# The first attention ordered by halves of the queries, with row maxima for each half, and its projection with fewer DMAs on two queues

## Chip, cores and metric

The kernel runs on the 8 cores of one Trainium2 chip. A core computes for itself, with no exchange between cores: cores 2c and 2c+1 both take token sequence c (1024 tokens of 128 features) and each writes one half of its output. The metric is the device time in microseconds of the slowest core, as a median of runs.

## What is computed

```python
x = x + attn_a(layernorm(x))     # 16 heads of 8 elements, bias log(exp(-|p_i - p_j|) + 1e-8)
x = x + ffn(layernorm(x))
x = x + attn_b(layernorm(x))     # 16 heads of 64 elements
x = x + ffn(layernorm(x))

def attn_a(x):                   # B, L, D = 4, 1024, 128; H = 16, Dh = 8
    q, k, v = split(x @ w_qkv)
    attn = softmax(einsum('bhid,bhjd->bhij', q, k) * Dh ** -0.5 + phi_bias(L))
    return einsum('bhij,bhjd->bhid', attn, v) @ w_proj + b_proj
```

## The kernel before

Engines go by the profile's names: PE (TensorE), DVE (VectorE), ACT (ScalarE), POOL (GpSimd), SP (the engine that issues the DMAs); `PEld` is PE's weight load. The program runs in stages: the projection of the first attention (`project_a`), the first attention (`attend_a`), feed-forward, second attention, feed-forward. All engines meet between two stages. The change touches the first two.

**Projection.** DVE normalizes the tokens, PE turns them and multiplies by the weights, and ACT, DVE and POOL split each query and key into three bfloat16 parts, so that bfloat16 products reach the accuracy wanted. SP stores the parts to DRAM (`store`, one DMA for each side and part) and reads them back (`load_parts`) into `aa_q` and `aa_k`, where one element of a head is one partition: an even head lies at partitions 0 to 50, an odd one at 64 to 114. Group 0 of the loads holds the first two pairs of heads and is issued by the projection; group 1, the other six pairs, is issued at the start of `attend_a`. Each group is 12 DMAs. POOL clears the two tensors for the values (`aa_vst` and `wb_big`) meanwhile.

**Attention.** It works on 8 pairs of heads, i, one even and one odd head at a time. For a pair there are three streams:

- *Maxima.* PE multiplies 128 queries with 512 keys for both heads into one of two buffers `psM`, and DVE reduces each buffer to a row maximum: 16 such "maxima" a pair (8 query tiles, two halves of the keys). When all 16 are there, DVE joins the two halves (`most`), POOL splits the result into three bfloat16 parts (`split_max`; for the first pair DVE does it), PE turns them into a `psM` buffer (a "turn"), DVE copies them to `aa_mT`, and SP moves them with two DMAs into three partitions of `aa_q`. There the score matmul subtracts them by itself, as further elements of the product.
- *Scores.* A score matmul of 128 keys with 512 queries goes to one of three buffers `psS`, and ACT takes its exponential into `aa_prob`. POOL multiplies the diagonal block by `aa_near`.
- *Values.* PE multiplies `aa_prob` with the values into `psO`, several score steps later. At a pair's end ACT copies `psO` to `aa_oT`, POOL weighs it, PE adds it up into a `psM` buffer (an "out"), and DVE divides by the sums.

I call a *step* two scores (one for each head) with what PE does beside them: before, 16 steps a pair, for each key block first the one and then the other half of the queries. PE's order is written out by hand: in a step, score, one head's maximum matmul, score, the other head's, then the values of four steps earlier, and at fixed steps a turn or an out. Maxima run ahead of the scores: all 16 of pair 0 and 3 of pair 1 come ahead of the first score, and later each step computes the maximum that is 20 steps ahead. Eight matmuls with no use, `keep_busy`, stand ahead of the first turn, and eight ahead of the first score. A `psM` buffer is used again only when DVE is done with it (`use_done`), and the first score of a pair waits for its maxima's DMAs (`m_loaded`). Behind the maxima of pair 0, SP issues the loads of later stages in `prefetch`: `x`, `wproj`, `bproj` and `perm`, 2.7 MB.

Of the kernel before, what the change touches and what calls it, by code (L numbers as in the profile page):

```python
# [23 lines left out]
P = 128  # L24
# [17 lines left out]
VW = 32  # L42
# [3 lines left out]
A_FIRST = 4  # L46
# [25 lines left out]

def project_a(nc, t, d):


    with ExitStack() as c:
# [26 lines left out]
        def _(sp):  # L103
# [13 lines left out]
            for odd in range(2):  # L117
                row = odd * A_ODD + A_M
                sp.dma_start(t["aa_k"][row:row + 3, odd:HA:2, :], d["a_ones"].unsqueeze(1).broadcast_to([3, HA // 2, L]))\
                  .then_inc(consts, 16)  # L120
# [105 lines left out]
        def _(act):  # L226
# [520 lines left out]
def attend_a(nc, t, d):  # L747
# [9 lines left out]
    AHEAD = 4  # L757
    EARLY = 3
    LAST = NT - 1 - AHEAD // 2
    TURN = LAST + 1  # L760
    OUT = 3
    SPLIT = 6
    SPARE = 8

    def events(i):

        out = []
        for kb in range(NT):
            ahead = 1 if kb <= LAST else 2
            if i + ahead < NPAIR:  # L770
                out += [(kb, "max", j) for j in range(2)]
            if kb == TURN and i + 1 < NPAIR:
                out.append((kb, "turn", 0))
            if i == 0 and EARLY + kb < AHEAD:
                out.append((kb, "late", EARLY + kb))
            if kb == OUT and i > 0:
                out.append((kb, "out", 0))
        return out


    first = 2 * NT + 1 + EARLY
    start = {0: first}
    for n in range(NPAIR):
        start[n + 1] = start[n] + len(events(n))

    def use(i, kb, kind, tile=0):

        r = start[i] + events(i).index((kb, kind, tile))
        return r, r % 2

    def use_of_turn(p):
        return (2 * NT, 0) if p == 0 else use(p - 1, TURN, "turn")

    with ExitStack() as c:
        def sb(n, s, dt): return c.enter_context(nc.sbuf_tensor(n, s, dt))
        def ps(n, s, dt): return c.enter_context(nc.psum_tensor(n, s, dt))

        q, k, near = t["aa_q"], t["aa_k"], t["aa_near"]
        prob = sb("aa_prob", [P, 4, 2, L], F32)
        vst = t["aa_vst"]  # L800
        mx = sb("aa_mx", [P, 2, 2, NT], F32)
        most = sb("aa_most", [P, 2 * NT], F32)
        mrest = sb("aa_mrest", [P, 2 * NT], F32)
        mparts = sb("aa_mparts", [P, P], BF16)
        mT = sb("aa_mT", [3 * 2 * NT, P], BF16)
# [8 lines left out]
         m_zeroed, oT_copied, oT_ready, inverted, o_split, o_last) = (t["sems_a"][n] for n in A_SEMS[:15])  # L814

# [10 lines left out]
        def split_max(queue, engine, p):  # L826

            by_head = mparts[:, 0:6 * NT].rearrange("p (h s t) -> p h s t", h=2, s=3)
            parts = [by_head[:, :, part, :] for part in range(3)]
            whole, rest = (x[:].rearrange("p (h t) -> p h t", h=2) for x in (most, mrest))  # L830
            queue.wait_ge(m_split, 5 * p + 1)
            engine.tensor_copy(parts[0], whole).then_inc(m_split, 1)
            queue.wait_ge(m_split, 5 * p + 2)
            engine.tensor_tensor(rest, whole, parts[0], ALU.subtract).then_inc(m_split, 1)
            queue.wait_ge(m_split, 5 * p + 3)
            engine.tensor_copy(parts[1], rest).then_inc(m_split, 1)
            queue.wait_ge(m_split, 5 * p + 4)
            engine.tensor_tensor(parts[2], rest, parts[1], ALU.subtract).then_inc(m_split, 1)

# [3 lines left out]
        def _(sp):  # L843
# [6 lines left out]
            for p in range(NPAIR):  # L850

                sp.wait_ge(use_done, use_of_turn(p)[0] + 1)
                for h in range(2):
                    row = h * A_ODD + A_M
                    to = q[row:row + 3, p * 2 + h, :].rearrange("r (i e) -> r i e", e=P)
                    sp.dma_start(to, mT[h * 3 * NT:(h + 1) * 3 * NT, :]).then_inc(m_loaded, 16)

                sp.wait_ge(m_loaded, 32 * p + 32)
                prefetch(sp, t, d, p)

        @block.gpsimd
        def _(pool):
            null_values(nc, pool, t)

            def pair(i):
                for kb in range(NT):

                    pool.wait_ge(exp_done, (i * NT + kb) * 4 + 2 + 2 * (kb // (NT // 2)))
                    p = prob[:, kb % 4, :, kb * P:(kb + 1) * P]
                    nc.gpsimd.tensor_tensor(p, p, near[:, kb, :].unsqueeze(1).broadcast_to([P, 2, P]), ALU.mult)\  # L870
                      .then_inc(near_done, 1)
                    if kb == 1 and i > 0:

                        pool.wait_ge(oT_copied, i)
                        nc.gpsimd.tensor_tensor(oT[:], oT[:], t["aa_back"][:], ALU.mult).then_inc(oT_ready, 1)
                    if kb == 3:
                        spread_null_values(nc, t, i)
                    if kb == LAST and i + 1 < NPAIR:
                        pool.wait_ge(use_ready, use_of_turn(i)[0] + 1)
                        split_max(pool, nc.gpsimd, i + 1)  # L880
                    if kb == SPLIT and 0 < i < NPAIR - 1:
                        pool.wait_ge(use_done, use(i, OUT, "out")[0] + 1)
                        for n, (op, args) in enumerate(split_steps(i - 1)):
                            op(nc.gpsimd, *args).then_inc(o_split, 1)
                            pool.wait_ge(o_split, (i - 1) * 2 + n + 1)

            pool.wait_ge(consts, 16 * A_CONSTS)
            for i in range(NPAIR):
                pair(i)

        @block.scalar
        def _(act):
            nc.scalar.activation(warm[:], t["identf"][:, 0:1], ACT.Exp)

            def take_out(i):

                act.wait_ge(pv_done, i * NT + NT)
                if i > 0:

                    act.wait_ge(use_ready, use(i, OUT, "out")[0] + 1)  # L900
                nc.scalar.activation(oT[:], psO[:], ACT.Copy).then_inc(oT_copied, 1)  # L901

            def pair(i):
                for kb in range(NT):
# [1321 lines left out]
```

## Time and profile before

| | us |
|---|---|
| median of 3 runs (622.47 to 623.84) | 623.0 |
| profiled execution, its own time | 623.83 |
| its span, slowest core (core 5) | 621.9 |
| spans of the other cores | 618.4 to 620.4 |
| projection, until SP starts on the attention | 28.5 |
| first score of the attention to its last, core 5 | 55.0 to 230.3 |

A profile is one execution. Its span is the time from the first to the last instruction of a core, and the execution's own time lies 1.9 us above. Times below are microseconds from the span's start unless ns is written. A busy PE isn't one at its peak, and an idle engine costs nothing unless others wait for it.

### The profile page before, as it was taken

The page shows a single profiled execution, that of the slowest core. Times are in us where ns is not written, and L with a number is a line of the kernel's source. Part 1 is how long each engine was busy: PE and PEld are TensorE (multiplying, and loading weights), DVE is VectorE, ACT ScalarE, POOL GpSimd, SP SyncE. Part 2 cuts the span into 40 slices and gives each one's busy share as a digit, 9 for nine tenths or more (in the row PEclk, how much of TensorE's full clock was granted, in tenths as well). Part 3 has the DMA queues.
Part 4 walks back from the last instruction along what each step waited for, and adds up shares of the span by engine and source line. Part 5 has one row for each costly group of instructions (what it writes and reads, how often), then busy time and mean ns, then how long its engine had stood idle before and what let it go on. Part 6 is the DMA issues. An engine that isn't in the chain of part 4 may idle for free. (4 is left out here: it accounts for less than half of the span.)

```text
span 621.9 us, 15742 instructions; the slowest of 8 cores (618.4 to 621.9 us)
## 1 busy us (share of the span) xinstructions
PE 528.5 (85%) x6254; PEld 323.4 (52%) x6254; DVE 466.1 (75%) x845; ACT 418.9 (67%) x823; POOL 293.5 (47%) x381
## 2 busy tenths in 40 slices
PE   3258998998998897686967999998979999999865
PEld 2102232332233233453435798897448788889844
DVE  4597889897898302674997799985997689896374
ACT  2502788796787881544774689899777388989551
POOL 4120554553555551350872466664772266656172
PEclk9655799997899997896996799999989699999997
DMA  4494201000000005602355100000255100000710
GB/s 117 153 136 115 107 7 38 2 2 3 2 1 8 3 1 189 218 2 40 62 107 103 19 4 4 3 4 18 50 107 111 19 4 3 3 6 4 227 45 18
DMA packets 28282, 32.02 MB, mean 51 GB/s; under 512 B 6317, under 2 KB 23863, under 8 KB 27455
## 3 DMA queue, kind: packets, MB, share of 16 engines
q1 hardware_dynamic: 28209, 31.01, 20.3%
q8 instruction: 51, 0.84, 0.5%
q14 instruction: 22, 0.18, 0.1%
HBM read 21.63 MB, written 1.84 MB: 38 GB/s over the span
## 5 line engine op out<-in xcount | busy, mean ns | idle before, releaser
L912 ACT ACTIVATE aa_prob<-aa_psS 128x512 f32<-128x512 f32 x256 | 139.6, 596 | 59.4 <-PE aa_psS L1027 57.6
L930 DVE TENSOR_REDUCE aa_mx<-aa_psM 128x2 f32<-128x1024 f32 x128 | 148.8, 1218 | 19.5 <-PE aa_psM L1034 18.6
L1781 ACT ACTIVATE tb_hi<-b_psS 128x512 f16<-128x512 f32 x144 | 87.9, 610 | 31.1 <-PE b_psS L1677 25.8
L1833 POOL TENSOR_TENSOR tb_lo<-tb_full,tb_hi 128x512 f16<-128x512 f32 x64 | 73.9, 1157 | 71.2 <-ACT tb_full L1781 70.6
L1338 DVE TENSOR_REDUCE tb_nm<-b_psM 128x1 f32<-128x512 f32 (+7 forms) x128 | 92.1, 752 | 12.0 <-PE b_psM L1315 10.5
L1034 PE MATMUL aa_psM<-aa_k,aa_q 48*128 48x512 bf16 x256 | 79.0, 439 | 23.7 <-DVE aa_mx L930 12.2
L870 POOL TENSOR_TENSOR aa_prob<-aa_prob,aa_near 128x256 f32<-128x256 f32 x64 | 46.7, 730 | 96.3 <-ACT aa_prob L912 96.2
L1676 PE MATMUL b_psS<-tb_qa,tb_ka 128*128 128x128 f16 x576 | 90.1, 223 | 2.3 <-DMA tb_qb<-tb_turned 0.6
L1677 PE MATMUL b_psS<-tb_qb,tb_kb 94*128 94x128 f16 x576 | 89.7, 223 | 0.0
L1781 ACT ACTIVATE tb_full<-b_psS 128x512 f32<-128x512 f32 x144 | 87.9, 611 | 0.0
L1027 PE MATMUL aa_psS<-aa_q,aa_k 51*128 51x512 bf16 x256 | 83.2, 404 | 3.5 <-DMA aa_q<-aa_mT 3.4
L1854 DVE TENSOR_TENSOR tb_lo<-tb_full,tb_hi 128x512 f16<-128x512 f32 x80 | 56.1, 701 | 17.6 <-ACT tb_full L1781 17.0
L1711 PE MATMUL b_psO<-tb_v,tb_hi 128*128 128x65 f16 x576 | 66.5, 194 | 0.9 <-POOL tb_lo L1833 0.9
L1713 PE MATMUL b_psO<-tb_v,tb_lo 128*128 128x65 f16 x576 | 66.7, 194 | 0.0
L1712 PE MATMUL b_psO<-tb_v,tb_hi 128*128 128x64 f16 x576 | 66.4, 192 | 0.0
L1676 PEld LDWEIGHTS b_psS<-tb_qa,tb_ka 128*128 128x128 f16 x576 | 56.0, 100 | 5.6 <-ACT tb_full L1781 3.4
L1677 PEld LDWEIGHTS b_psS<-tb_qb,tb_kb 94*128 94x128 f16 x576 | 57.4, 100 | 0.0
L1313 PE MATMUL b_psM<-tb_kc,tb_qb 91*128 91x512 f16 x192 | 53.9, 355 | 3.6 <-DVE tb_nm L1338 1.5
L1711 PEld LDWEIGHTS b_psO<-tb_v,tb_hi 128*128 128x128 f16 x576 | 54.2, 98 | 4.5 <-ACT tb_full L1781 1.0
L1712 PEld LDWEIGHTS b_psO<-tb_v,tb_hi 128*128 128x128 f16 x576 | 53.0, 98 | 0.8 <-issue 0.3
L1713 PEld LDWEIGHTS b_psO<-tb_v,tb_lo 128*128 128x128 f16 x576 | 53.0, 97 | 0.0
L1091 PE MATMUL aa_psO<-aa_prob,aa_vst 128*32 128x256 f32 (+1 forms) x576 | 43.8, 389 | 1.3 <-ACT aa_oT L901 1.3
(259 smaller groups left out, 1065.4 us busy)
## 6 DMA issues: line engine op xcount, KB each, us to landing
tw<-in_tw_dram SPq DMA_DIRECT2D x2, 2048.0 KB, 13.4
perm<-in_perm_dram SPq DMA_DIRECT2D x1, 2048.0 KB, 11.6
tb_kb<-tb_ka SPq DMA_DIRECT2D x8, 256.0 KB, 4.6
tb_ka<-tb_ka SPq DMA_DIRECT2D x8, 256.0 KB, 3.9
tb_qa<-in_tw_dram SPq DMA_DIRECT2D x1, 2048.0 KB, 9.9
tb_ka<-in_tw_dram SPq DMA_DIRECT2D x1, 2048.0 KB, 16.9
parts<-pa_parts SPq DMA_DIRECT2D x6, 256.0 KB, 2.5
tb_qb<-tb_qa SPq DMA_DIRECT2D x6, 256.0 KB, 3.4
```

The source lines that it names most:

```text
L912: nc.scalar.activation(prob[:, kb % 4, h, half * 512:half * 512 + 512], psS[(at * 4 + 2 * half + h) % 3][:], ACT.Exp).then_inc(exp_done, 1)
L930: v.tensor_reduce(mx[:, tile % 2, :, tile // 2], psM[which][:].rearrange("p (h q) -> p h q", h=2), AX.X, ALU.max, negate=True).then_inc(us ...
L1027: mm.matmul(psS[at % 3][:], head(k, rows[h], i * 2 + h, kb * P, (kb + 1) * P), head(q, rows[h], i * 2 + h, half * 512, half * 512 + 512), ...
L1034: return mm.matmul(psM[which][:, h * 512:h * 512 + 512], head(q, qk_rows[h], p * 2 + h, qb * P, (qb + 1) * P), head(k, qk_rows[h], p * 2 + ...
L1338: ins = v.tensor_reduce(nm[:, q:q + 1], M[:, col:col + (q + 1) * P], AX.X, ALU.max, negate=True)
L1676: m.matmul(out, row("ka", P, n, *keys), row("qa", P, n, *queries), start=True, stop=False)
L1677: ins = m.matmul(out, row("kb", B_ROWS, n, *keys), row("qb", B_ROWS, n, *queries), start=False, stop=(q != kb))
L1711: m.matmul(out, hi[:, r, cols], v1, start=False, stop=False, skip_group_check=True)
L1712: m.matmul(out[:, 0:DB], hi[:, r, cols], v2, start=False, stop=False, skip_group_check=True)
L1713: ins = m.matmul(out, lo[:, r, cols], v1, start=False, stop=(q == kb), skip_group_check=True)
L1781: a.activation(to[:, r, :], psS[(par + u) % 2][:], ACT.Exp).then_inc(s["exp_done"], 1)
L1833: p.tensor_tensor(lo[:, r, :], full[:, r, :], hi[:, r, :], ALU.subtract).then_inc(s["lo_pool"], 1)
```

## The change

The attention's steps are put in another order: all 8 key blocks for the first half of a pair's queries, then all 8 for the second half. Step g is step `g % 16` of pair `g // 16`, and its half is `g % 16 // 8`. Maxima are needed for one half at a time, so there are 16 turns G instead of 8, each for 8 maxima, with 3 KB per DMA instead of 6. A score waits for the maxima of its own half. Eleven maxima stand ahead of the first turn and two behind it; in step g PE and DVE work on maximum u = g + 13. Three steps lie between a turn and the half that uses it (before, two between it and its pair). POOL does every split. The values of the first step of a pair are put off by one step, to be issued together with those of the second.

In the projection, one DMA stores both sides of a part. Group 0 holds only the first pair, and group 1 the other seven; six loads of group 0 are issued by SP and six by ACT, two ahead of each of its last three copies. `aa_q` and `aa_k` hold the even and the odd head of a pair at one place, so that a load writes consecutive bytes of a partition. POOL clears the second tensor for the values only after the normalization.

```diff
-A_FIRST = 4
+A_FIRST = 1
...
-def load_parts(sp, t, d, group, part):
-
-    first, last = ((0, A_FIRST), (A_FIRST, HA))[group]
+def load_parts(engine, t, d, group, part, odds=(0, 1)):
+
+    pairs = (slice(0, A_FIRST), slice(A_FIRST, HA // 2))[group]
     at, count = A_RUNS[part]
     for side, n in enumerate(("aa_q", "aa_k")):
-        for odd in range(2):
+        for odd in odds:
             src = d["parts"][side, 3 - count:3] if side else d["parts"][side, 0:count]
-            src = src.rearrange("s (e h) q -> (s e) h q", e=DA)[:, first + odd:last:2, :]
+            src = src.rearrange("s (e j o) q -> (s e) o j q", e=DA, o=2)[:, odd, pairs, :]
             row = odd * A_ODD + at * DA
-            sp.dma_start(t[n][row:row + count * DA, first + odd:last:2, :], src)\
-              .then_inc(t["sems_a"][f"loaded{group}"], 16)
+            engine.dma_start(t[n][row:row + count * DA, pairs, :], src).then_inc(t["sems_a"][f"loaded{group}"], 16)

...
             def store(part):
-                for side in range(2):
-                    sp.dma_start(d["parts"][side, 2 - part if side else part], parts[:, side, part])\
-                      .then_inc(s[f"stored{part}"], 16)
+                to = d["parts"].rearrange("a b p l -> p (a b) l")[:, part:6 - part:5 - 2 * part, :]
+                sp.dma_start(to, parts[:, :, part]).then_inc(s[f"stored{part}"], 16)

             sp.wait_ge(s["part1"], 4)
             store(0)
@@ -134,8 +132,8 @@
             sp.wait_ge(s["part3k"], 2)
             store(2)
             for part in range(3):
-                sp.wait_ge(s[f"stored{part}"], 32)
-                load_parts(sp, t, d, 0, part)
+                sp.wait_ge(s[f"stored{part}"], 16)
+                load_parts(sp, t, d, 0, part, (0,))

...
-            for eight in range(2):
-                nc.gpsimd.memset(t["aa_vst"][eight], 0.0).then_inc(s["v_zeroed"], 1)
+            nc.gpsimd.memset(t["aa_vst"][0], 0.0).then_inc(s["v_zeroed"], 1)
+            pool.wait_ge(s["xn_ready"], 2)
+            nc.gpsimd.memset(t["aa_vst"][1], 0.0).then_inc(s["v_zeroed"], 1)
...
+                    if (side, eight) != (0, 0):
+                        part = 2 * side + eight - 1
+                        act.wait_ge(s[f"stored{part}"], 16)
+                        load_parts(a, t, d, 0, part, (1,))
                     a.activation(t["aa_vst"][eight][:, :, :, side, 2 * VG:3 * VG], v_a[:, :, eight * 8:eight * 8 + 8], ACT.Copy)
...
+    KB = NT
+    STEPS = 2 * KB
+    TOTAL = NPAIR * STEPS
+    LEAD = 13
+    FIRST_TURN = 10
+    TURN = 4
+    OUT = 7
+    LAG = 4
+    RING = 8
+    SPLIT = 9
+    NULLS_AT = 7
     SPARE = 8

...
+    def events(g):
+
+        i, at = divmod(g, STEPS)
+        out = [("max", g + LEAD)] if g + LEAD < TOTAL else []
+        if (g + TURN) % KB == 0 and 0 < (g + TURN) // KB < 2 * NPAIR:
+            out.append(("turn", (g + TURN) // KB))
+        if at == OUT and i > 0:
+            out.append(("out", i - 1))
         return out

-
-    first = 2 * NT + 1 + EARLY
...
+
+            for e in ahead:
+                if e[0] == "max":
+                    free_for(e[1])
+                    max_score(e[1], 0)
+                    max_score(e[1], 1).then_inc(use_ready, 1)
+                else:
+                    pe.wait_ge(consts, 16 * A_CONSTS)
+                    if SPARE:
+                        keep_busy(psS[0][:], 0, SPARE)
+                    other(e)
             if SPARE:
                 keep_busy(psS[1][:], 1, SPARE)
-            for i in range(NPAIR):
-                pair(i)
-            for kb in range(NT - 2, NT):
-                for part in range(2):
-                    values(NPAIR - 1, kb, part)
-            turn_out(NPAIR - 1, start[NPAIR], start[NPAIR] % 2)
...
+                    if u < TOTAL:
+                        if h == 0:
+                            free_for(u)
+                        ins = max_score(u, 1 - h)
+                        if h:
+                            ins.then_inc(use_ready, 1)
+                    elif SPARE and u not in (TOTAL, TOTAL + 1, TOTAL + 2):
+                        if h == 0 and u == TOTAL + 3:
+                            pe.wait_ge(use_done, last - 1)
+                        keep_busy(psM[last % 2][:, (1 - h) * 512:(2 - h) * 512], 1 - h)
+                if g >= LAG and (g < STEPS or g % STEPS != LAG):
+                    if g >= STEPS and g % STEPS == LAG + 1:
+                        values(g - LAG - 1)
+                    values(g - LAG)
+                for e in events(g):
+                    other(e)
+            for g in range(TOTAL - LAG, TOTAL):
+                values(g)
+            turn_out(NPAIR - 1)

@@ -2052,8 +2042,8 @@
                                (sb(c, "aa_vst", [P, 4096], F32)[:], big[:])]
                 t["aa_back"] = sb(c, "aa_back", [P, 512], F32)
                 t["aa_pick"] = sb(c, "aa_pick", [P, 4 * VG], F32)
```

SP's queue at the start of the attention before, from the last two loads of group 1 on (`parts` are the split queries and keys in DRAM, `aa_mT` the maxima on their way into `aa_q`):

```order
L69 DMA aa_q<-parts 24x6x1024 x2
L69 DMA aa_k<-parts 24x6x1024 x2
L856 DMA aa_q<-aa_mT 3x8x128 [waits aa_use_done]
L856 DMA aa_q<-aa_mT 3x8x128
L2015 DMA x<-in_x_dram 128x8x128 [waits aa_m_loaded]
L2022 DMA wproj<-in_wproj_dram 128x128
L2022 DMA bproj<-in_bproj_dram 128x128
L2019 DMA perm<-in_perm_dram 128x8192
```

The same place after:

```order
L69 DMA aa_q<-parts 24x7x1024 x2
L69 DMA aa_k<-parts 24x7x1024 x2
L849 DMA aa_q<-aa_mT 3x4x128 [waits aa_use_done]
L849 DMA aa_q<-aa_mT 3x4x128
L2005 DMA x<-in_x_dram 128x8x128 [waits aa_m_loaded]
L2012 DMA wproj<-in_wproj_dram 128x128
L2012 DMA bproj<-in_bproj_dram 128x128
L2009 DMA perm<-in_perm_dram 128x8192
L849 DMA aa_q<-aa_mT 3x4x128 [waits aa_use_done]
L849 DMA aa_q<-aa_mT 3x4x128
```

The pair's loads grew from six head pairs to seven (`24x6x1024` to `24x7x1024`), the maxima come in two transfers, and the second of them stands behind `perm`.

DVE's order over one pair in the middle before, from one turn's copy to the next (`aa_most` is the join, `aa_rsum` and `o` belong to an out):

```order
L947 COPY aa_mT<-aa_psM 48x128 [waits aa_m_loaded,aa_use_ready]
L930 TENSOR_REDUCE aa_mx<-aa_psM 128x2 [waits aa_use_ready] x10
L953 RECIPROCAL aa_rsum<-aa_psM 128x16 [waits aa_use_ready]
L957 TENSOR_TENSOR o<-aa_psM,aa_rsum 128x8x8 [waits aa_inverted]
L957 TENSOR_TENSOR o<-aa_psM,aa_rsum 128x8x8
L930 TENSOR_REDUCE aa_mx<-aa_psM 128x2 [waits aa_use_ready,aa_use_done]
L930 TENSOR_REDUCE aa_mx<-aa_psM 128x2 [waits aa_use_ready] x3
L938 TENSOR_TENSOR aa_most<-aa_mx 128x16 [waits aa_m_split,aa_use_done]
L930 TENSOR_REDUCE aa_mx<-aa_psM 128x2 [waits aa_m_split,aa_use_ready]
L930 TENSOR_REDUCE aa_mx<-aa_psM 128x2 [waits aa_use_ready]
L947 COPY aa_mT<-aa_psM 48x128 [waits aa_m_loaded,aa_use_ready]
```

DVE after, from a turn's copy over the out to the join ahead of the turn after next:

```order
L958 COPY aa_mT<-aa_psM 24x128 [waits aa_m_loaded,aa_use_ready]
L939 TENSOR_REDUCE aa_mx<-aa_psM 128x2 [waits aa_use_ready] x3
L964 RECIPROCAL aa_rsum<-aa_psM 128x16 [waits aa_use_ready]
L968 TENSOR_TENSOR o<-aa_psM,aa_rsum 128x2x4x8 [waits aa_inverted]
L968 TENSOR_TENSOR o<-aa_psM,aa_rsum 128x2x4x8
L939 TENSOR_REDUCE aa_mx<-aa_psM 128x2 [waits aa_use_ready,aa_use_done]
L939 TENSOR_REDUCE aa_mx<-aa_psM 128x2 [waits aa_use_ready] x2
L950 TENSOR_TENSOR aa_most<-aa_mx 128x8 [waits aa_m_split,aa_use_done]
L939 TENSOR_REDUCE aa_mx<-aa_psM 128x2 [waits aa_use_ready] x2
L958 COPY aa_mT<-aa_psM 24x128 [waits aa_m_loaded,aa_use_ready]
L939 TENSOR_REDUCE aa_mx<-aa_psM 128x2 [waits aa_use_ready] x6
L950 TENSOR_TENSOR aa_most<-aa_mx 128x8 [waits aa_m_split,aa_use_done]
```

A join and a copy of `aa_mT` now come after every 8 reductions instead of every 16; the out stands where it stood.

## Rows read from the trace of the kernel before

**Rows 1.** Granted clock and span by core: us, mean granted clock.

```profile
core 0: 620.4 us, clock 0.906
...
core 5: 621.9 us, clock 0.904
```

**Rows 2.** Busy time by stretch, core 5: length, then PE, PEld, DVE, ACT, POOL, PEclk, DMA, GB/s.

```profile
80.00:105.00 25.00, 22.56 (x257) 7.03 (x250) 22.68 (x24) 20.79 (x40) 12.92 (x18) 1.00 0.07 17
```

**Rows 3.** Timeline of the projection: start, length, engine, line, what; POOL and SP queue.

```profile
4.39 3.51 POOL L219 MEMSET wb_big<- 128x4096 f32 x1
...
18.13 3.86 SPq L126 DMA_DIRECT2D parts<-pa_parts  x6
...
22.03 0.96 SPq L69 DMA_DIRECT2D aa_q<-parts  x2
...
26.76 0.89 SPq L69 DMA_DIRECT2D aa_k<-parts  x2
...
28.49 0.34 SPq L845 DMA_DIRECT2D null_diag<-in_b_diag_dram  x1
```

**Rows 4.** One line of DVE in the projection: ns shortest/median/longest, first and last start.

```profile
L158 DVE TENSOR_SCALAR pa_var<-pa_mv x2: 169/1047/1925, 6.0 to 8.4; 128x4 f32<-128x4 f32 x2
```

**Rows 5.** Timeline of the attention's start: PE, SP queue and ACT; idle time before in brackets.

```profile
30.01 1.04 PE L1034 MATMUL aa_psM<-aa_k,aa_q 48*128 48x512 bf16 x4 [11.26 <-DMA aa_k<-parts]
...
51.24 1.63 SPq L856 DMA_DIRECT2D aa_q<-aa_mT  x2
...
54.05 0.41 SPq L2015 DMA_DIRECT2D x<-in_x_dram  x1
...
56.74 0.43 SPq L2019 DMA_DIRECT2D perm<-in_perm_dram  x1
56.90 0.60 ACT L912 ACTIVATE aa_prob<-aa_psS 128x512 f32<-128x512 f32 x1 [26.90 <-PE aa_psS L1027]
```

**Rows 6.** Busy time while group 1 is loaded, core 5; columns as in group 2.

```profile
30.50:51.50 21.00, 13.24 (x45) 2.83 (x41) 19.28 (x22) 0.00 (x0) 3.19 (x2) 0.50 0.81 131
```

**Rows 7.** DMA issues: count, KB each, median us from issue to landing.

```profile
perm<-in_perm_dram SPq DMA_DIRECT2D x1, 2048.0 KB, 11.6
...
wb_big<-in_wq_dram SPq DMA_DIRECT2D x1, 512.0 KB, 17.2
```

**Rows 8.** Timeline of PE: a step of pair 0, and the first scores of pairs 2 and 3.

```profile
69.81 0.39 PE L1027 MATMUL aa_psS<-aa_q,aa_k 51*128 51x512 bf16 x1
...
102.21 0.39 PE L1027 MATMUL aa_psS<-aa_q,aa_k 51*128 51x512 bf16 x1 [0.54 <-DMA aa_q<-aa_mT]
...
123.61 0.39 PE L1027 MATMUL aa_psS<-aa_q,aa_k 51*128 51x512 bf16 x1 [0.54 <-DMA aa_q<-aa_mT]
```

**Rows 9.** Timeline of DVE and ACT in pair 2, from its out to its turn.

```profile
112.70 0.26 DVE L953 RECIPROCAL aa_rsum<-aa_psM 128x16 f32<-128x16 f32 x1 [0.28 <-PE aa_psM L1071]
...
113.38 4.62 DVE L930 TENSOR_REDUCE aa_mx<-aa_psM 128x2 f32<-128x1024 f32 x4
118.03 0.24 DVE L938 TENSOR_TENSOR aa_most<-aa_mx 128x16 f32<-128x16 f32 x1
118.38 2.36 DVE L930 TENSOR_REDUCE aa_mx<-aa_psM 128x2 f32<-128x1024 f32 x2
120.65 0.21 DVE L947 COPY aa_mT<-aa_psM 48x128 bf16<-48x128 bf16 x1
121.47 2.36 DVE L930 TENSOR_REDUCE aa_mx<-aa_psM 128x2 f32<-128x1024 f32 x2 [0.61 <-PE aa_psM L1034]
...
113.02 6.63 ACT L912 ACTIVATE aa_prob<-aa_psS 128x512 f32<-128x512 f32 x12 [1.03 <-PE aa_psS L1027]
```

**Rows 10.** The score matmuls of core 6: ns shortest/median/longest, first and last start.

```profile
L1027 PE MATMUL aa_psS<-aa_q,aa_k x256: 377/386/631, 54.8 to 226.7; 51*128 51x512 bf16 x128
```

**Rows 11.** The same line of core 5.

```profile
L1027 PE MATMUL aa_psS<-aa_q,aa_k x256: 377/386/631, 55.0 to 230.3; 51*128 51x512 bf16 x128
```

**Rows 12.** Busy time by stretch in pair 4, core 5; columns as in group 2.

```profile
144.00:148.00 4.00, 3.77 (x28) 0.52 (x24) 2.44 (x3) 2.26 (x5) 1.45 (x2) 0.50 0.01 2
```

More of the change, by code:

```diff
@@ L756, in attend_a, with nears, has_near @@
     NPAIR = HA // 2
[L757 to L762, printed above, removed]
-    SPARE = 8
[L765 to L777, printed above, removed]
-        return out
-    first = 2 * NT + 1 + EARLY
[L782 to L792, printed above, removed]
+    KB = NT
[9 more added lines that the diff above has]
+    NULLS_AT = 7
+    SPARE = 8
+    def events(g):
[5 more added lines that the diff above has]
+            out.append(("out", i - 1))
+        return out
+    ahead = [("max", u) for u in range(FIRST_TURN + 1)] + [("turn", 0)] + [("max", u) for u in range(FIRST_TURN + 1, LEAD)]
+    uses = ahead + [e for g in range(TOTAL) for e in events(g)] + [("out", NPAIR - 1)]
+    number = {e: r for r, e in enumerate(uses)}
+    def nears(g):
+        i, at = divmod(g, STEPS)
+        half, kb = divmod(at, KB)
+        return i * NT + (min(kb, NT // 2 - 1) + 1 if half == 0 else max(kb, NT // 2 - 1) + 1)
+    def has_near(g):
+        half, kb = divmod(g % STEPS, KB)
+        return kb // (NT // 2) == half
     with ExitStack() as c:
@@ L824, in split_steps @@
             return (copy, (hi, o)), (minus, (lo, o, hi))
[L826 to L838, printed above, removed]
         block = c.enter_context(nc.Block())
@@ L861, in _ @@
         @block.gpsimd
         def _(pool):
-            null_values(nc, pool, t)
[L865 to L885, printed above, removed]
@@ new lines, in _, with split_max @@
+            g_ = nc.gpsimd
+            def split_max(G):
+                by_head = mparts[:, 0:3 * NT].rearrange("p (h s t) -> p h s t", h=2, s=3)
+                parts = [by_head[:, :, part, :] for part in range(3)]
+                whole, rest = (x[:].rearrange("p (h t) -> p h t", h=2) for x in (most, mrest))
+                if G == 0:
+                    pool.wait_ge(m_zeroed, 1)
+                else:
+                    pool.wait_ge(use_ready, number["turn", G - 1] + 1)
+                pool.wait_ge(m_split, 5 * G + 1)
+                g_.tensor_copy(parts[0], whole).then_inc(m_split, 1)
+                pool.wait_ge(m_split, 5 * G + 2)
+                g_.tensor_tensor(rest, whole, parts[0], ALU.subtract).then_inc(m_split, 1)
+                pool.wait_ge(m_split, 5 * G + 3)
+                g_.tensor_copy(parts[1], rest).then_inc(m_split, 1)
+                pool.wait_ge(m_split, 5 * G + 4)
+                g_.tensor_tensor(parts[2], rest, parts[1], ALU.subtract).then_inc(m_split, 1)
@@ L887, in _ @@
+            split_max(0)
+            null_values(nc, pool, t)
             pool.wait_ge(consts, 16 * A_CONSTS)
-            for i in range(NPAIR):
-                pair(i)
+            for g in range(TOTAL):
+                step(g)
         @block.scalar
@@ new lines, in other @@
+            def other(e):
+                kind, which = e
+                if kind == "turn":
+                    turn_max(which)
+                elif kind == "out":
+                    turn_out(which)
+            for e in ahead:
+                if e[0] == "max":
+                    free_for(e[1])
+                    max_score(e[1], 0)
+                    max_score(e[1], 1).then_inc(use_ready, 1)
+                else:
+                    pe.wait_ge(consts, 16 * A_CONSTS)
+                    if SPARE:
+                        keep_busy(psS[0][:], 0, SPARE)
+                    other(e)
@@ L1139, in _ @@
             if SPARE:
                 keep_busy(psS[1][:], 1, SPARE)
[L1141 to L1146 removed]
+            last = number["out", NPAIR - 1]
+            for g in range(TOTAL):
+                u = g + LEAD
+                for h in range(2):
+                    score(g, h)
+                    if u < TOTAL:
[12 more added lines that the diff above has]
+                    values(g - LAG)
+                for e in events(g):
+                    other(e)
```

313 lines of the change are left out of this document (138 added, 175 removed).

## Prediction

> **What bounds the kernel now.** I read the spans of the cores first. Core 5 is the slowest with 621.9 us, the next one has 620.4 [rows 1]. The profiled execution took 623.83 us, 0.8 above the median of 623.0; I sum against the profile and apply the difference to the median. The busy time by stretch shows an attention in which three engines are nearly full at once: of 25 us PE works 22.56, DVE 22.68, ACT 20.79 [rows 2]. So a wait removed on one of them is worth only what the next one leaves. I therefore follow the stage through three places: the way to the first exponential, the steps of pair 0, and one pair of the middle.
>
> The first maximum starts at 30.01, after PE waited 11.26 us for the loads of group 0; the first exponential comes at 56.90 [rows 5], 26.9 us later, and ACT idles all that time. In the middle a pair takes 123.61 - 102.21 = 21.40 us, and PE waits 0.54 us for the DMA of the maxima at each of those two starts [rows 8]. ACT needs 6.63 us for 12 exponentials, so a step without waits takes 1.11 us, 17.7 a pair [rows 9]; the other 3.7 us are the turn, the out and waits around them.
>
> **DVE is what limits a pair.** Four reductions take 4.62 us and two take 2.36, that is 1.13 us from one to the next, the last of a run 1.23. From the start of four reductions to the start of the two behind the join are 5.00 us, so the join costs 5.00 - 4 x 1.13 = 0.48. From the turn's copy to the next reduction are 121.47 - 120.65 = 0.82 (0.61 of it idle: the next maximum shares its buffer with the one just reduced, and PE can start it only then). A turn thus costs DVE 1.30. An out costs 0.28 of waiting, 113.38 - 112.70 = 0.68 of work and 0.10 for the longer last reduction, 1.06 [rows 9]. Over a pair before: 16 x 1.13 + 1.30 + 1.06 = 20.4, and 1.0 of waits on PE makes the 21.40.
>
> **The change, part by part.**
>
> *Projection.* DVE's small variance instruction took 1925 ns, its twin 169 ns [rows 4]; the long one, from 6.0, ended with POOL's clearing of the second tensor (4.39 + 3.51 = 7.90) [rows 3]. With the clearing moved, 1.76 us go there. What follows needs the second half's statistics too, so I take 0.8, between 0 and 1.76. The clearing now lies over three small DVE instructions ahead of the splitting of queries and keys, and can hold them: I take back 0.3. That is the place where a rule speaks against the edit. The Trainium skill (SBUF — State Buffer, Who interferes with whom) says that DVE and GpSimd share a port pair as an exclusive lock, and whichever issues first blocks the other for the whole instruction. The 1925 ns agree; by the rule alone up to the whole 3.5 us of the moved clearing could fall on DVE again, most of it while DVE waits for ACT anyway.
>
> SP's six stores take 3.86 us and its 12 loads run from 22.03 to 27.65 [rows 3]. After, three stores take about 1.9, and each queue issues six loads. The last part is stored no earlier, so the end moves less than the count of issues: the six end at 18.13 + 3.86 = 21.99, two issues of 0.64 fewer in the way make the third store start at 20.7; landed 3 us later (as the maxima: 51.24 to 54.05 [rows 5]), 23.7, two loads of 0.47 each on ACT, a copy, 25.3; less 0.5 from above 24.8. Six loads at SP's 0.48 behind the first parts' leave SP at the attention at about 26 instead of 28.49. ACT issues no DMA in this trace; bounded by 0.4 to 1.2 us each on SP, its six make -0.5 to +4 us. I take 1.9 us earlier (26.6) as the value, and 27.6 for the first maximum, as group 0 halves.
>
> *To the first score.* Six maxima fewer stand ahead of it, 6 x 1.13 = 6.8; POOL's split lies under `keep_busy`. On the engines alone the first exponential would come 26.9 - 6.8 = 20.1 us after the first maximum, at 47.7. But the maxima's two DMAs are the last in SP's queue behind group 1. Before, group 1 and the null values, 2.75 MB, ran at 131 GB/s in 30.5 to 51.5 [rows 6], to about 51; the maxima were issued at 51.24, just behind it, and had landed at 54.05 [rows 5]. After, group 1 starts 1.9 earlier and carries 0.39 MB more, 3.0 us at that rate: it ends at 52.1, while the maxima are issued at about 43. That a transfer waits for those ahead of it in the queue shows where 512 KB, issued behind 4 MB, took 17.2 us, when 2 MB alone took 11.6 [rows 7]. So the first score comes at 52.2 and the first exponential at 52.9, 4.0 us earlier than now and not 9.2.
>
> *Pair 0.* Step 8 started at 69.81, 12.9 us after the first exponential [rows 8, 5]. One extra maximum in the first two steps goes (1.1), a turn comes in (0.3): 65.0. But step 8 now needs the second turn, whose DMAs stand behind `perm`. From the landing of the first maxima to that of `perm` were 56.74 + 11.6 - 54.05 = 14.3 us [rows 5, 7]. So step 8 starts at 52.2 + 14.3 + 0.1 = 66.6, 3.2 earlier than before.
>
> *The steps after.* DVE then has 107 maxima to go instead of 100, for it is 13 ahead and not 20. Its sum is 107 x 1.13 + 13 turns x 1.30 + 6 outs x 1.06 = 120.9 + 16.9 + 6.4 = 144.2. PE has less: 1.11 a step and about 1 for an out and 0.2 for a turn. The maxima land 2.75 us after the copy (120.86 to 123.61) [rows 8, 9]. The next reduction starts at 121.47, PE's step about 0.4 later at 121.9, and two more steps of 1.11 lie ahead of the half's first score: it needs them at 124.1, 3.2 after the copy, and nothing waits there. Behind the last maximum come 12 steps at 1.11, an out and two small waits, 15.1. The last score starts at 66.6 + 144.2 + 15.1 = 225.9. Core 6 has it at 226.7 now, core 5 at 230.3 [rows 10, 11]. The difference is a lower granted clock: 0.50 in 144 to 148 [rows 12], just after a pair's start.
>
> Sum: on a core without such a stretch -0.8 us. Core 5 would win 4.4 if both of its stretches at 1.2 GHz went, but then another core with 620.4 is the slowest, so at most 0.8 + 1.5 = 2.3. I take half of that 1.5: **-1.6 us, 621.4**.
>
> **Rivals.**
>
> *The first maxima don't wait for group 1* (to 614.3). Near the end of group 1 not all DMA engines are busy (share 0.81 [rows 6]), and the small transfer might use free ones. First exponential at 47.7, step 8 at 59.5, 7.1 us better; halfway 618. The row of 17.2 us speaks against it. The Trainium skill (DMA: Bandwidth & Descriptors, Queues, rings and completion order) has descriptors consumed in ring order on each DMA engine, but a copy split over up to 16 rings, not always all. The first would keep my gate, the second loosen it.
>
> *The second turn of a pair is free* (619.1). If DVE stays at 21.40 a pair instead of 16 x 1.13 + 2 x 1.30 + 1.06 = 21.74, because it only fills idle time, 107/16 x 0.34 = 2.3 us come back. Against it: DVE runs without a break from the out to the turn.
>
> *The maxima of a half land late* (slower, 626). They have 0.4 us to spare. If the two DMAs take over 3.2 us from the copy, PE stops at each of 13 half starts, and DVE with it; at 3.5 us, 0.35 each, that is +4.6. Against it: each DMA carries half.
>
> *More stretches at half clock* (slower, 624.6). Twice as many halts could let the clock fall twice as often. Core 5 lost 3.6 us by two such stretches, 1.8 each. One more of them in the slowest core, 1.8, instead of one less, is +3.2 on my value. For my view: each halt is shorter, since none waits for a DMA.
>
> **Chances.** My case 0.40 (own range 619.8 to 623.0), first maxima early 0.21, second turn free 0.12, late landing 0.13, half clock 0.14. This kernel's runs tell 0.2% from no change, 1.25 us: faster is below 621.75. Faster: 0.23 of my case and 0.31 of the two better ones, 0.54. Slower: 0.12 and 0.11, 0.23. Same: 0.23. The range takes in halfway to the best rival's bound and the slower ones: 615.5 to 626.0.
>
> **What would show it.** Right: first maximum near 27.6, first exponential near 53 with PE waiting for `aa_mT`'s DMA and DVE idle for about 7 us before it; step 8 near 66.6 behind the same DMA; pairs of about 21.7 us with DVE hardly idle; no wait for that DMA at later halves. Wrong: a first exponential before 50, pairs under 21.3, or a wait for the DMA at each half.

## Result: 0.8% slower, and the profile after

The changed kernel takes 628.4 us, the median of 4 runs (627.16 to 629.73), against 622.9 before (with a fourth run to the three of the table): 5.5 us more, a ratio of 1.0077 with a 95% interval of 1.0059 to 1.0095. The profiled execution took 627.67 us, 3.84 more than that of before. 621.4 was forecast, with a range of 615.5 to 626.0.

The slowest core is now core 1 (span and mean granted clock by core; [rows 1] before):

```profile
core 1: 625.9 us, clock 0.899
...
core 7: 619.3 us, clock 0.908
```

The way to the first score comes first, from timelines of core 1 (start, length, engine, line, what; in brackets the idle time before and what ended it). They answer to [rows 3, 5, 8].

```profile
26.05 0.32 SPq L837 DMA_DIRECT2D null_diag<-in_b_diag_dram  x1
26.70 1.03 PE L1035 MATMUL aa_psM<-aa_k,aa_q 48*128 48x512 bf16 x4 [8.71 <-DMA aa_k<-parts]
...
42.40 1.64 SPq L849 DMA_DIRECT2D aa_q<-aa_mT  x2
...
54.65 0.40 SPq L2005 DMA_DIRECT2D x<-in_x_dram  x1
54.77 0.58 PE L1027 MATMUL aa_psS<-aa_q,aa_k 51*128 51x512 bf16 x1 [8.26 <-DMA aa_q<-aa_mT]
...
67.94 0.49 PE L1027 MATMUL aa_psS<-aa_q,aa_k 51*128 51x512 bf16 x1
```

The first maximum moved from 30.0 to 26.7. The maxima are issued at 42.40 and not at 51.24, but land only at 54.65, and PE stands 8.26 us for them. Step 8, at 67.94, is 1.9 us earlier than before. So the attention entered its steady part ahead. The score matmuls of core 1 (ns shortest/median/longest, first and last start; [rows 10, 11]) show where it ended:

```profile
L1027 PE MATMUL aa_psS<-aa_q,aa_k x256: 377/386/631, 54.8 to 234.8; 51*128 51x512 bf16 x128
```

The last score is at 234.8; core 5 before had 230.3, and core 6, which had no stretch at half clock, 226.7. What follows the last score is as long as it was (625.9 - 234.8 = 391.1, before 621.9 - 230.3 = 391.6). The loss thus lies between step 8 and the last score. Three stretches of 3.4 us in pair 2 show it (length, busy time of PE, PEld, DVE, ACT, POOL, granted clock, DMA share, GB/s):

```profile
102.30:105.70 3.40, 3.40 (x60) 1.47 (x52) 3.37 (x4) 3.32 (x8) 2.27 (x4) 1.00 0.47 137
105.74:109.15 3.41, 2.11 (x23) 0.68 (x21) 2.80 (x5) 2.79 (x6) 3.02 (x8) 1.00 0.00 0
109.15:112.56 3.41, 3.41 (x42) 1.47 (x35) 2.09 (x2) 1.44 (x3) 2.73 (x1) 0.50 0.04 9
```

PE is full, then busy for 2.11 of 3.41 us, and then the granted clock is 0.50, its lower level of 1.2 GHz, for 3.41 us. What PE did there (steps 4 and 5 of the pair):

```profile
105.82 0.39 PE L1027 MATMUL aa_psS<-aa_q,aa_k 51*128 51x512 bf16 x1
...
106.05 0.38 PE L1027 MATMUL aa_psS<-aa_q,aa_k 51*128 51x512 bf16 x1
107.22 0.22 PE L1056 MATMUL aa_psM<-identb,aa_mparts 128*128 128x128 bf16 x1 [0.80 <-POOL aa_mparts L876]
...
108.26 0.39 PE L1035 MATMUL aa_psM<-aa_k,aa_q 48*128 48x512 bf16 x2 [0.51 <-DVE aa_mx L939]
...
108.80 1.65 PE L1089 MATMUL aa_psO<-aa_prob,aa_vst 128*32 128x256 f32 x20
110.38 0.60 PE L1027 MATMUL aa_psS<-aa_q,aa_k 51*128 51x512 bf16 x1
```

Step 4 has a turn but no values, since the change puts those off to step 5. So nothing stands between the second score (106.05) and the turn (107.22), which waits 0.80 us for POOL's split; 0.51 us follow while DVE frees a buffer. I call these 1.3 us the halt. The same halt stands in step 4 of pairs 1 to 6 (in pair 7, where no maximum is left, only a first piece of 0.96). From pair 1 on, every stretch at half clock begins in step 5 or 6, behind such a halt: 3 on cores 3, 4 and 7, 4 on cores 5 and 6, and 5 on cores 0, 1 and 2, by the granted clock. None begins behind the other turn of a pair, in step 12, where PE has values to do ahead of it and waits 0.15 and then 0.51 us. Before, four cores had no stretch, three had one and core 5 two, one of them 6.8 us long; all of these begin in step 14 or 15. A pair with such a stretch and one without, core 1, same columns as above:

```profile
101.37:124.69 23.32, 21.36 (x239) 7.59 (x236) 19.91 (x24) 17.97 (x34) 12.21 (x21) 0.93 0.09 26
147.94:169.72 21.78, 19.83 (x238) 7.07 (x235) 19.80 (x24) 17.96 (x34) 12.21 (x21) 1.00 0.01 2
```

A stretch costs 23.32 - 21.78 = 1.54 us. Five are 7.7 us. From step 8 to the last score core 1 takes 234.77 - 67.94 = 166.8 us; less 7.7 are 159.1, where 159.3 (144.2 + 15.1) was forecast.

The experiments ran on three other chips, where the granted clock of some cores stood at 0.81 for long stretches, in the kernel before too, so that its runs take 629 us and more there: each ratio below is to the kernel before on the same chip, and rows of the attention are read on cores without such a stretch.

### The profile page after: what moved, and what is told of

Read it like the earlier page. It is cut to its first block and busy times, and to the rows that moved or that the text cites. A ratio compares the mean times of both kernels' runs of the same rounds, so it can differ in the third digit from the quotient of the medians.

```text
span 625.9 us, 16210 instructions; the slowest of 8 cores (619.3 to 625.9 us)
## 1 busy us (share of the span) xinstructions
PE 532.1 (85%) x6378; PEld 330.7 (53%) x6378; DVE 466.8 (75%) x857; ACT 419.8 (67%) x823; POOL 300.2 (48%) x417
## 5 line engine op out<-in xcount | busy, mean ns | idle before, releaser
L1027 PE MATMUL aa_psS<-aa_q,aa_k 51*128 51x512 bf16 x256 | 85.4, 411 | 8.3 <-DMA aa_q<-aa_mT 8.3
L885 POOL TENSOR_TENSOR aa_prob<-aa_prob,aa_near 128x256 f32<-128x256 f32 x64 | 46.8, 731 | 50.6 <-ACT aa_prob L927 50.6
```

The source lines that it names most:

```text
L1027: mm.matmul(psS[n % 3][:], head(k, rows[h], i * 2 + h, kb * P, (kb + 1) * P), head(q, rows[h], i * 2 + h, half * 512, half * 512 + 512), s ...
```

## Experiments

Theory A: PE's halt in step 4 lets the clock fall. Theory B: the clock falls because DVE's slower pace leaves PE less to do, wherever it halts. A second question is what holds the first maxima's DMAs: theory C, the loads ahead of them in SP's queue, as forecast; rival D, busy DMA engines, whatever the queue.

| kernel | ratio to before [95%] | stretches at half clock a core, pairs 1 to 6 | pair without one | first score | last score |
|---|---|---|---|---|---|
| changed, first chip | 1.008 [1.006, 1.010] | 3 to 5 | 21.79 | 50.4 to 55.3 | 228.3 to 234.8 |
| changed, again | 1.001 [0.997, 1.005] | 4 to 5 | 21.79 | 51.1 to 54.4 | 231.2 to 235.6 |
| values not put off | 0.983 [0.974, 0.993] | 0 | 21.37 | 52.7 to 54.9 | 222.5 to 225.2 |
| the same again | 0.989 [0.982, 0.996] | 0 | 21.37 | 50.5 to 55.1 | 220.9 to 225.1 |
| matmuls in step 4 | 0.998 [0.990, 1.007] | 0 | 21.79 | 50.7 to 54.8 | 223.7 to 229.7 |
| matmuls in step 9 | 1.010 [1.004, 1.016] | 5 to 6 | 22.25 | 50.7 to 55.5 | 235.6 to 239.2 |
| before, values put off | 1.000 [0.992, 1.007] | 0 to 2 | 21.42 to 21.50 | 54.1 to 55.6 | 226.6 to 229.5 |
| group 1 on ACT | 1.005 [0.999, 1.012] | 4 to 5 | 21.79 | 51.1 to 53.5 | 230.1 to 234.8 |
| all loads on ACT | 0.991 [0.983, 0.998] | 0 | 21.36 | 50.6 to 52.2 | 220.1 to 222.6 |
| three groups | 0.996 [0.990, 1.001] | 0 | 21.36 | 53.5 to 56.2 | 223.2 to 226.1 |
| loads and perm on ACT | one run, 627.7 us | 0 | 21.36 | 53.0 to 54.7 | 221.9 to 225.1 |
| pair by pair | 0.973 [0.963, 0.983] | 0 | 21.37 | 43.8 to 46.1 | 213.8 to 217.9 |

(A stretch of 6.8 us counts as two, one of 10.2 as three; times in us. Times in the expectations are those of the first chip; on the others the ratios answer to them.)

**Values not put off.**

```diff
-                if g >= LAG and (g < STEPS or g % STEPS != LAG):
-                    if g >= STEPS and g % STEPS == LAG + 1:
-                        values(g - LAG - 1)
+                if g >= LAG:
                     values(g - LAG)
```

> The changed kernel, with the values of a pair's first step issued in step 4 again, ahead of the turn, and not put off to step 5. Theory A (PE's halt at step 4, where nothing stands between the second score and the turn that waits 0.79 us for the split, lets the clock fall): the stretches at half clock in pairs 1 to 6, now 3 to 5 on each core, go to 0 or 1, a pair takes 21.8 to 22.1 us (the values may wait 0.3 for the copy of psO), the last score comes at 225 to 229 and the time is 621.5 to 624. Theory B (DVE's slower pace lets the clock fall, wherever PE halts): 3 to 5 stretches a core stay, time 627 to 630.

Steps 4 and 5 of pair 2, PE, core 0:

```profile
102.24 0.38 PE L1027 MATMUL aa_psS<-aa_q,aa_k 51*128 51x512 bf16 x1
103.04 0.64 PE L1089 MATMUL aa_psO<-aa_prob,aa_vst 128*32 128x256 f32 x8 [0.42 <-ACT aa_oT L918]
103.62 0.23 PE L1056 MATMUL aa_psM<-identb,aa_mparts 128*128 128x128 bf16 x1
...
104.46 0.39 PE L1035 MATMUL aa_psM<-aa_k,aa_q 48*128 48x512 bf16 x2 [0.29 <-DVE aa_mx L939]
```

The values wait 0.42 us for ACT's copy of `psO`, then fill the time of the split, and the turn waits for nothing. All eight cores hold the full clock from pair 1 on (core 0, 135 us of the attention):

```profile
75.00:210.00 135.00, 126.11 (x1488) 44.46 (x1488) 124.02 (x144) 114.49 (x212) 77.73 (x129) 1.00 0.03 8
```

The last score comes at 222.5 to 225.2, ahead of both kernels. The clock does what A says, and B falls here. But a pair takes 21.37 and not A's 21.8 to 22.1, and the last score comes ahead of A's 225 to 229, so putting off cost something besides the clock. DVE shows it, first the reductions behind a turn in the changed kernel (core 3), then most of a pair in this one (core 0):

```profile
129.62 1.23 DVE L939 TENSOR_REDUCE aa_mx<-aa_psM 128x2 f32<-128x1024 f32 x1 [0.61 <-PE aa_psM L1035]
131.16 2.36 DVE L939 TENSOR_REDUCE aa_mx<-aa_psM 128x2 f32<-128x1024 f32 x2 [0.32 <-PE aa_psM L1035]
```

```profile
97.19 4.61 DVE L939 TENSOR_REDUCE aa_mx<-aa_psM 128x2 f32<-128x1024 f32 x4
101.83 0.30 DVE L950 TENSOR_TENSOR aa_most<-aa_mx 128x8 f32<-128x8 f32 x1
102.06 2.34 DVE L939 TENSOR_REDUCE aa_mx<-aa_psM 128x2 f32<-128x1024 f32 x2
104.32 0.20 DVE L958 COPY aa_mT<-aa_psM 24x128 bf16<-24x128 bf16 x1
105.13 3.49 DVE L939 TENSOR_REDUCE aa_mx<-aa_psM 128x2 f32<-128x1024 f32 x3 [0.61 <-PE aa_psM L1035]
...
109.59 3.49 DVE L939 TENSOR_REDUCE aa_mx<-aa_psM 128x2 f32<-128x1024 f32 x3
113.12 0.17 DVE L950 TENSOR_TENSOR aa_most<-aa_mx 128x8 f32<-128x8 f32 x1
113.20 2.35 DVE L939 TENSOR_REDUCE aa_mx<-aa_psM 128x2 f32<-128x1024 f32 x2
```

With two steps' values in step 5 PE comes late with the next maximum, and from 129.62 to 131.16 are 1.54 us where 1.13 is usual: 0.41 a pair. In this kernel the three reductions behind the turn, from 105.13, follow each other without a gap.

A repetition, timed beside the changed kernel:

> The changed kernel with the values not put off, timed again beside the changed kernel on one chip. Theory A: no stretch at half clock in pairs 1 to 6, 4 to 7 us (0.6 to 1.1%) below the changed kernel and 0 to 0.6% below the kernel before. Theory B: within 1 us of the changed kernel.

> The changed kernel as it is, on the chip of these runs: 3 to 6 stretches at half clock a core, all from step 5 of a pair, and 0.6 to 1.0% above the kernel before.

0.989 against 1.001: 1.2% apart, a little more than the first expectation's 0.6 to 1.1%, and again no stretch in pairs 1 to 6 against 4 to 5 a core. The changed kernel isn't slower than before there by a measurable amount, where the second expectation had 0.6 to 1.0%: that part missed.

**Matmuls of no use in step 4, and as a control in step 9.** The second run has 9 in the place of 4.

```diff
+                if g >= STEPS and g % STEPS == 4:
+                    pe.wait_ge(exp_done, 2 * g)
+                    keep_busy(psS[(2 * g + 2) % 3][:], 0, 3)
                 for e in events(g):
```

> The changed kernel, with three matmuls of no use (0.65 us together) in step 4 of each pair but the first, between the second score and the turn; the values stay put off. Theory A: the halt of 0.79 is filled to 0.15, the stretches at half clock go to 0 or 1 a core, pairs take 21.8, time 621.5 to 624. Theory B: a pair still takes 21.8 and DVE is as busy, PE has 3% more to do in a pair; no fewer than 2 stretches a core, time 626 to 630.

> The same three matmuls in step 9 of each pair but the first, where PE has no long halt; the control for the run with them in step 4. Theory A: the halt at step 4 is as it was, 3 to 5 stretches a core stay, and the matmuls cost 0 to 0.6 us a pair, time 628 to 633. Theory B: the number of stretches falls as in the run with them in step 4, time equal to that run within 1.5 us.

Step 4, PE, with the matmuls there (core 2), and its granted clock over 135 us:

```profile
103.10 0.82 PE L1050 MATMUL aa_psS<-aa_k,aa_q 48*128 48x512 bf16 x3
104.05 0.22 PE L1056 MATMUL aa_psM<-identb,aa_mparts 128*128 128x128 bf16 x1
...
105.09 0.39 PE L1035 MATMUL aa_psM<-aa_k,aa_q 48*128 48x512 bf16 x2 [0.51 <-DVE aa_mx L939]
```

```profile
75.00:210.00 135.00, 127.24 (x1478) 44.92 (x1474) 123.09 (x142) 111.96 (x207) 75.71 (x125) 1.00 0.03 8
```

With the matmuls in step 9 (core 4) the halt is back, and so is the fall:

```profile
106.04 0.22 PE L1056 MATMUL aa_psM<-identb,aa_mparts 128*128 128x128 bf16 x1 [0.79 <-POOL aa_mparts L876]
```

```profile
103.60:107.01 3.41, 2.18 (x22) 0.72 (x22) 3.38 (x5) 3.28 (x7) 2.65 (x8) 1.00 0.00 0
107.01:110.42 3.41, 3.34 (x27) 1.22 (x27) 1.36 (x3) 0.79 (x2) 3.41 (x2) 0.52 0.04 9
...
75.00:210.00 135.00, 124.69 (x1358) 44.49 (x1350) 112.73 (x132) 101.76 (x188) 70.90 (x115) 0.92 0.03 8
```

The same work in the same pair keeps the clock up in one place and not in the other, so B falls. In step 4 the second piece of the halt, 0.51 us, is still there, and no stretch follows it: what had to be filled was the first. The pair stays at 21.79, as it must if the 0.41 comes from the doubled values. The ratio of that run, 0.998, decides nothing, as its interval holds 1; what decides is the granted clock of cores 2, 3, 6 and 7. In step 9 there are even more stretches, 5 to 6 a core, than the 3 to 5 that were expected.

**The kernel before with the values put off.**

```diff
-                            if kb >= 2:
+                            if i > 0 and kb == 2:
+                                for part in range(2 if n // 2 else 0):
+                                    values(i, 0, part)
+                            elif kb >= 2:
                                 values(i, kb - 2, n // 2)
```

> The kernel before, with one thing of the change alone: the values of a pair's first key block and first half (step 4's) are put off to step 5. No turn stands in step 4 here. Theory A with the turn as a necessary part (values put off and a turn that waits for the split at the same step): 0 to 1 stretches at half clock a core as before, pairs 21.4 to 21.8, time up by 0 to 2 us. If putting the values off is enough by itself: 2 to 5 stretches a core, time up by 3 to 7 us.

Six cores have a stretch and two have none; two of the six have one of 6.8 us, the others one of 3.4. That is a little more than before and far from the changed kernel, and all of them begin where those of before did, in step 14 or 15, none behind the step without values. Where no turn stands behind that step, PE goes on at once, and on core 5 the clock stays at 1.00 (123.36 of 135 us busy). So putting off isn't enough by itself; that it takes the turn at the same step agrees with this and with the matmuls in step 4, but the turn was not moved alone. On core 5 PE's wait for the copy of `psO` (2.6 us over the 135 us before) is gone here too, but its wait for the maxima's DMA grew from 2.4 to 4.3 us, and the time is the same.

**Group 1 on ACT, then the null values too.**

```diff
-            for part in range(3):
-                load_parts(sp, t, d, 1, part)
...
             nc.scalar.activation(warm[:], t["identf"][:, 0:1], ACT.Exp)
+            for part in range(3):
+                load_parts(nc.scalar, t, d, 1, part)
```

> The changed kernel, with the 12 loads of group 1 issued by ACT at its start of the attention and not by SP; the maxima's DMAs then have no large load ahead of them in SP's queue. Theory C (the first score waits for those loads because its maxima stand behind them in one queue): the maxima land 3 us after their issue at 42.4, the first exponential comes at 47 to 49 instead of 51 to 56, step 8 comes 4 to 7 us earlier, and the time is 622 to 624.5, with the stretches at half clock as they are. Rival D (the 16 DMA engines are busy, whatever the queue): the maxima land at 50 to 55 as now, time 627.5 to 630.

> The changed kernel with the values not put off, and with the three loads of the null values and group 1 issued by ACT: then nothing large stands ahead of the first maxima in SP's queue. With group 1 alone on ACT the maxima still landed at 51 to 52, 3 us behind the 384 KB of null values that had stayed ahead of them. Theory C (the queue): the maxima land 3 to 4 us after their issue at 42, the first exponential comes at 47 to 48, PE then waits at step 3 for group 1 until 52 to 55, step 8 comes at 62 to 64 against 66.1 with the values not put off alone; 2 to 4 us off the time. Rival D (the DMA engines are full while group 1 runs, whatever the queue): the maxima land at 49 or later, step 8 at 65 to 67, no gain.

SP's queue in each, core 0: the maxima's issue, and the next instruction, which waits for their landing.

```profile
42.09 1.63 SPq L847 DMA_DIRECT2D aa_q<-aa_mT  x2
51.70 0.41 SPq L2005 DMA_DIRECT2D x<-in_x_dram  x1
```

```profile
41.74 1.68 SPq L844 DMA_DIRECT2D aa_q<-aa_mT  x2
50.49 0.41 SPq L2003 DMA_DIRECT2D x<-in_x_dram  x1
```

After the first run I took the 384 KB of null values, still ahead in SP's queue, for the cause. With those gone too, the maxima land 8.75 us after their issue, in a queue that holds nothing else. C falls. D isn't shown as it was worded either: the DMA engines were not full all that time (core 0; the DMA share is the last number but one).

```profile
42.00:46.00 4.00, 3.85 (x12) 1.04 (x7) 2.36 (x2) 0.00 (x0) 0.00 (x0) 0.50 0.80 168
46.00:50.00 4.00, 0.00 (x0) 0.00 (x0) 0.00 (x0) 0.00 (x0) 0.00 (x0) 0.50 0.48 112
```

The maxima's first packet moved at 48.19, 6.45 us after the issue.

**Three groups, and perm behind them.** Both kernels have the loads on ACT; the first also has pair 1 as a group of its own.

> As the run with all loads on ACT, but with group 1 cut in two (pair 1 first, then pairs 2 to 7), and perm, 2 MB, issued by ACT behind them, so that neither the maxima of the second half nor step 3 wait for a large load. Theory C: first exponential at 47 to 48, no wait at step 3, step 8 at 59 to 61, last score at 215 to 218, 5 to 7 us less than with the values not put off alone. Rival D: first exponential after 49, step 8 after 63, less than 3 us of gain.

> As the run with all loads on ACT, with perm behind group 1 on ACT as well, group 1 whole. If perm on SP's queue delays the second half's maxima, step 8 comes earlier than in that run by up to 3 us; if step 3's wait for group 1 sets it, by less than 0.5.

The first missed theory C's numbers: with perm's 2 MB on ACT's queue as well the first score came later, not earlier, at 53.0 to 56.2 in the two kernels against 50.6 to 52.2. The second missed both of its cases, for step 8 came later too, at 65.4 to 68.4 against 63.5 to 66.1. More traffic in the other queue delays the maxima; that is D's side.

**Pair by pair.**

```diff
-                if half == 0:
+                if half == 0 and p + 2 < NPAIR:
+                    for part in range(3):
+                        load_parts(sp, t, d, p + 2, part)
+                elif half == 1:
                     prefetch(sp, t, d, p)
...
-PREFETCH = {0: ("x", "wproj", "bproj", "perm"), 1: ("gw1",
+PREFETCH = {0: (), 1: ("x", "wproj", "bproj"), 2: ("gw1",
...
+            3: ("w1", "tb1", "b1", "w2"), 4: ("perm0",), 5: ("perm1",), 7: ("perm3",),
```

> The changed kernel with the values not put off, and the loads cut up so that none of them runs while the first maxima move: pair 1 alone is loaded at the attention's start, pair p + 2 behind the maxima of pair p, x, wproj and bproj a pair later, and perm in four parts in pairs 4 to 7. With the loads on another queue the maxima's first packet still moved only as group 1 ended, so rival D (busy DMA engines, whatever the queue) is now the theory. If it holds: the maxima land 3 us after their issue at 42, the first exponential comes at 47 to 48, step 8 at 59 to 63, the last score at 215 to 220, and the time is 4 to 8 us below that of the run with the values not put off. If not, first exponential after 50 and less than 2 us of gain.

This kernel has the values not put off as well, a group of loads for each pair, and perm in four parts. SP's queue, core 0; then the stretches around the maxima and the score matmuls:

```profile
42.71 1.62 SPq L849 DMA_DIRECT2D aa_q<-aa_mT  x2
45.43 0.61 SPq L69 DMA_DIRECT2D aa_q<-parts  x2
```

```profile
38.00:42.00 4.00, 3.81 (x10) 1.17 (x10) 2.40 (x3) 0.00 (x0) 3.41 (x4) 0.50 0.00 0
42.00:46.00 4.00, 4.00 (x15) 1.60 (x16) 2.57 (x3) 0.00 (x0) 0.00 (x0) 0.50 0.01 2
```

```profile
L1030 PE MATMUL aa_psS<-aa_q,aa_k x256: 377/386/631, 45.5 to 215.8; 51*128 51x512 bf16 x128
```

All is on SP's queue again, but the DMA engines are idle (share 0.00 from 38 to 42) when the maxima come: they land 2.7 us after the issue (2.70 to 2.73 on the eight cores), step 8 starts at 57.2 to 60.2, and the last score at 213.8 to 217.9. The ratio of 0.973 is the best of the study, and its interval lies below 1. So it is the traffic at that moment that counts, and not whose queue it is in; what in that traffic holds a small transfer for 6 us, with the engines half idle at the end, stays open. The Trainium skill (DMA: Bandwidth & Descriptors, Queues, rings and completion order) has a semaphore's increment land only after every earlier write of the same DMA engine, across its queues. No run here shows that rule at work: with all loads on ACT most of the 8.75 us had gone by before the maxima's first packet, and on core 1 they landed at 51.84, ahead of the last packet in ACT's queue at 53.44.

## Why the prediction was wrong

*Clearing and projection: right, a little short.* DVE's long variance instruction [rows 4] is down to 170 ns:

```profile
L156 DVE TENSOR_SCALAR pa_var<-pa_mv x2: 169/170/170, 6.2 to 7.6; 128x4 f32<-128x4 f32 x2
```

SP reaches the attention at 26.05 (26.6 forecast), the first maximum is at 26.70 (27.6). No DVE instruction was held by the moved clearing, so the 0.3 taken back wasn't needed.

*First score: the right wait, the wrong reason.* PE waits 8.26 us for the maxima's DMA and the first exponential is at 55.38 on core 1; 52.9 was forecast, and the first scores of the cores spread over 50.4 to 55.3. The maxima did wait while group 1 was moved, but the runs with the loads in another queue show that it was the traffic and not the place in SP's queue. The rival that they slip past it got 0.21 and was wrong on every core; its share of 0.81 was that of the whole 21 us, and where the share was 0.48, in the run with all loads on ACT, they had still not slipped past.

*Step 8: the number by luck.* It starts at 63.4 to 68.7 on the eight cores, in the middle at 66.1, and 66.6 was forecast. But the forecast had it wait for the second turn's DMAs behind `perm`, and PE stands still for them on two cores only, 5 and 7 (0.93 and 0.63 us). Core 5:

```profile
68.68 0.39 PE L1027 MATMUL aa_psS<-aa_q,aa_k 51*128 51x512 bf16 x1 [0.93 <-DMA aa_q<-aa_mT]
```

On the other six it comes 11.7 to 12.6 us after the first exponential, by PE's own pace; the forecast without that DMA had 65.0 - 52.9 = 12.1. Later first exponentials made up for the missing wait.

*DVE's sum: right total by luck, two wrong terms.* 21.74 a pair was forecast and 21.79 is measured, but with the values not put off it is 21.37. The two joins were priced at 0.48 each. With half the elements they cost 102.06 - 97.19 - 4 x 1.13 = 0.35 and 113.20 - 109.59 - 3 x 1.13 = 0.22, in all 0.39 less. From a turn's copy to the next reduction are 0.81 us, as taken. The doubled values in step 5, priced at nothing, cost that 0.41 again.

*The clock: the step that failed.* The forecast set the stretches at half clock in the likeliest case to one fewer in the slowest core, because "each halt is shorter, since none waits for a DMA", and the rival with more of them, at 0.14, counted one more. Those halts did go, and no stretch begins in step 14 or 15 any more, where all of before's did. But the put-off values left a new one, which stood in the change's own words (values of the first step put off, a turn at the same step). The sum has a turn at 0.2 us of PE and nothing for the 0.80 that PE waits at it. What came of it are 3 to 5 stretches of 1.54 us a core. On core 1 the last score is 8.9 us behind the forecast's 225.9: 7.7 are its five stretches, 1.3 the later step 8, and the rest of the way is 0.2 shorter than the sum. Two figures of that rival were off as well. Its 1.8 us each came from core 5's 3.6, but one of core 5's two stretches was 6.8 us long. And its +3.2 doesn't come out of its terms: 1.8, and the 0.75 that the value took for one stretch less, make 2.6.

With the values not put off the last scores, 220.9 to 225.2 on other chips, are 1.5 to 5.8 us ahead of the 226.7 that core 6 had before without a stretch, and the ratios are 0.983 and 0.989: the rest of the change is a gain.

What stays open: the halt stands in pairs 1 to 6 of a core, and the clock falls behind three to five of the six. That isn't random: on core 1 the stretches begin 7.2, 7.8 and 8.4 us into pairs 1 to 3, pair 4 goes without, and then they begin 7.7 and 8.3 us into pairs 5 and 6. All eight cores show this, about 0.6 us later from pair to pair until one goes without. What sets it wasn't tried.

## What to carry to other kernels

For each step that loses work to another place, look at what then stands alone beside a wait: here 0.64 us of values cover a turn's wait for POOL, and without them a halt of 1.3 us cost 1.5 us through the clock in three to five of six pairs, and doing them in the next step cost 0.4 us in each. A sum over the engine that limits can come out right with two wrong terms, so check each against its own rows. A small transfer on the critical path wants the large loads issued behind it: here another queue for them didn't help, and later loads did.

## What the runs showed of the hardware

That the clock falls behind a halt of 1.3 us, in pieces of 0.80 and 0.51, I had not expected, since PE as a whole was no idler than before; behind 0.42 and 0.29 us (values not put off), 0.51 alone (matmuls in step 4) or 0.15 and 0.51 (step 12) it never fell. Core 1 before kept 1.00 over 135 us of which PE was busy for 122.05, 90.4%, and the pair of 21.78 us after has 91.0% (19.83 us).

```profile
75.00:210.00 135.00, 122.05 (x1359) 39.65 (x1351) 118.00 (x129) 112.35 (x209) 71.63 (x103) 1.00 0.03 8
```

And two DMAs of 3 KB, alone in their queue, took 8.75 us beside the traffic of another queue (DMA share 0.80 from 42 to 46 and 0.48 from 46 to 50), and 2.7 us where the engines had been idle.
